# Two tables for the routed sums of a mixture-of-experts layer

## The edit

Each expert's first 96 product rows are added into acc_rows, its last 96 into a second table, acc2_rows, each half waiting only for the same half of the expert before. The second table begins with tanh(g) times the context's mean in three tiles of each batch and zeros in the fourth; for that the means are computed at the start of stage 1 and not at its end, and stored 16 times 256 KB. Stage 3 loads both tables (32 loads of 256 KB where there were 16) and adds them for all 16 tiles, where it added the means to 12. The means lie in the fourth weight buffer, so that expert's weights wait for the stores. The wait of layer 1's adds has a semaphore of its own, and some waits of stage 3 are narrower. The tables of words are new for stages 1 and 3.

```diff
-DVE_1 = "bqb stat.0.0 stat.0.1 stat.0.2 stat.0.3 eps.0 mask1 rsq.0 mask2 stat.1.0 ...
+DVE_1 = "bqb mask1 mask2 means.0 stat.0.0 stat.0.1 stat.0.2 stat.0.3 eps.0 rsq.0 stat.1.0 ...
-PE_1 = "qbias query flip.0.0 flip.0.1 ...
+PE_1 = "qbias mean.0 query flip.0.0 flip.0.1 mean.1 ...
-SP_3 = "loadx.0 loadx.1 small sdown loadx.3 hn3.0.0 ...
+SP_3 = "loadx.0 sdown small loadx.3 hn3.0.0 hn3.0.1 loadx.1 ...
...
+        ACC2 = nc.dram_tensor("acc2_rows", [ROWS, D], F32, kind="Internal").ap()
...
-        MN = [S(MN0 + 512 * i, D) for i in range(4)]
+        MN = [WR[3][:, 512 * i:512 * (i + 1)] for i in range(4)]
...
+        X2 = [S(MN0, 4, D), S(19456, 4, D), S(2048, 4, D), S(MN0, 4, D)]
...
                 elif kind == "mean":
-                    e.wait_ge(s_dve, dv("accx", 0, 3) if b == 0 else dv("means", b - 1))
-                    e.matmul(PB[1][:, :], CON[0:64, C_INV:C_INV + 128], CTX[0:64, b, :], ...
+                    e.wait_ge(l_ctx, 32)
+                    e.wait_ge(s_dve, dv("mask2") if b == 0 else dv("means", b - 1))
+                    e.matmul(PB[7][:, :], CON[0:64, C_INV:C_INV + 128], CTX[0:64, b, :], ...
...
                 elif kind == "turnl":
                     e.wait_ge(l_lb, 16)
-                    e.wait_ge(s_dve, dv("means", 3))
+                    e.wait_ge(s_dve, dv("accx", 0, 3))
...
                 elif kind == "addm":
-                    e.wait_ge(l_xb[b], 64)
+                    e.wait_ge(l_xb[b], 128)
                     for i in range(4):
-                        tensor(xr[b][:, i, :], xr[b][:, i, :], MN[TILES[4 * b + i] // 4], ALU.add)
+                        tensor(xr[b][:, i, :], xr[b][:, i, :], X2[b][:, i, :], ALU.add)
...
                 elif kind == "add":
                     if b == 0:
                         stores_landed(e, l_acc)
-                    else:
-                        e.wait_ge(l_add[0], 16 * b)
-                        e.wait_ge(l_add[1], 16 * b)
+                        e.wait_ge(l_acc2, 256)
                     for h in range(2):
+                        if b:
+                            e.wait_ge(l_add[h], 16 * b)
                         if h == 0:
                             e.wait_ge(s_act, av("yout", b))
                         else:
                             e.wait_ge(s_dve, dv("yout", b))
...
-                        e.indirect_dma_start(ACC, off, YS[(2 * b + h) % 4], None, compute_op=ALU.add).then_inc(l_add[h], 16)
+                        e.indirect_dma_start((ACC, ACC2)[h], off, YS[(2 * b + h) % 4], None, compute_op=ALU.add).then_inc(l_add[h], 16)
...
+                elif kind == "acc2":
+                    e.wait_ge(s_dve, dv("means", b))
+                    for i in range(3):
+                        e.dma_start(ACC2[tile_of(b, i), :], MN[b]).then_inc(l_acc2, 16)
+                    e.dma_start(ACC2[tile_of(b, 3), :], a["zero"][0:128, :]).then_inc(l_acc2, 16)
...
                     for j in range(4):
                         e.dma_start(xr[b][:, j, :], ACC[tile1_of(b, j), :]).then_inc(l_xb[b], 16)
+                        e.dma_start(X2[b][:, j, :], ACC2[tile1_of(b, j), :]).then_inc(l_xb[b], 16)
```

More of the change, by code:

```diff
@@ L53, in constants @@
     return c, l0, l1
-PE_1 = "qbias query flip.0.0 flip.0.1 flip.0.2 flip.0.3 match.0 flip.1.0 flip.1.1 matcht.0 flip.1.2 flip.1.3 match.1 flip.2.0 flip.2.1 matcht.1 wturn.0 flip.2.2 mix.0.0 mix.0.1 flip.2.3 mix.0.2 mix.0.3 match.2 matcht.2 wturn.1 mix.1.0 flipb.0.0 mix.1.1 flipb.0.1 mix.1.2 flipb.0.2 flipb.0.3 mix.1.3 route.0 routet.0 wturn.2 mix.2.0 mix.2.1 flipb.1.0 flipb.1.1 flipb.1.2 flipb.1.3 route.1 count.0 mix.2.2 routet.1 gate.0.0 mix.2.3 upp.0.0 flip.3.0 flip.3.1 flipb.2.0 flipb.2.1 flip.3.2 flip.3.3 count.1 match.3 upp.0.1 matcht.3 flipb.2.2 flipb.2.3 upp.1.0 route.2 wturn.3 gate.0.1 mix.3.0 routet.2 mix.3.1 mix.3.2 gate.1.0 mix.3.3 flipb.3.0 flipb.3.1 count.2 flipb.3.2 flipb.3.3 route.3 routet.3 down1.0.0 down1.0.1 gate.1.1 down1.0.2 gate.2.0 down1.0.3 count.3 upp.1.1 upp.2.0 mean.0 down1.1.0 gate.2.1 down1.1.1 down1.1.2 down1.1.3 mean.1 upp.2.1 mean.2 down1.2.0 down1.2.1 down1.2.2 down1.2.3 mean.3 turnl turn.0"
@@ L58 @@
-ACT_1 = "tanh rlog.0 msb norm.0.0 norm.0.1 turn1.0.0 turn1.0.1 norm.0.2 norm.0.3 turn1.0.2 turn1.0.3 rlog.1 norm.1.0 norm.1.1 matchc.0 turn1.1.0 rlog.2 turn1.1.1 norm.1.2 norm.1.3 turn1.1.2 turn1.1.3 norm.2.0 norm.2.1 pexp.0 matchc.1 norm.2.2 turn1.2.0 norm.2.3 wt.0 turn1.2.1 turn1.2.2 turn1.2.3 matchc.2 rlogb.0 pexp.1 wt.1 normb.0.0 normb.0.1 turn1b.0.0 turn1b.0.1 pexp.2 rlog.3 normb.0.2 normb.0.3 turn1b.0.2 turn1b.0.3 routec.0 soft1.0 wt.2 soft2.0 rlogb.1 soft3.0 normb.1.0 normb.1.1 turn1b.1.0 turn1b.1.1 normb.1.2 normb.1.3 turn1b.1.2 turn1b.1.3 routec.1 soft1.1 soft2.1 silu1.0.0 soft3.1 rlogb.2 norm.3.0 norm.3.1 norm.3.2 norm.3.3 normb.2.0 normb.2.1 turn1b.2.0 turn1b.2.1 turn1.3.0 turn1.3.1 turn1.3.2 turn1.3.3 normb.2.2 normb.2.3 matchc.3 turn1b.2.2 turn1b.2.3 pexp.3 routec.2 wt.3 silu1.0.1 soft1.2 soft2.2 soft3.2 silu1.1.0 rlogb.3 normb.3.0 normb.3.1 turn1b.3.0 turn1b.3.1 normb.3.2 normb.3.3 turn1b.3.2 turn1b.3.3 routec.3 soft1.3 soft2.3 soft3.3 silu1.1.1 silu1.2.0 silu1.2.1 turn.0"
@@ L59 @@
-DVE_1 = "bqb stat.0.0 stat.0.1 stat.0.2 stat.0.3 eps.0 mask1 rsq.0 mask2 stat.1.0 stat.1.1 stat.1.2 stat.1.3 eps.1 stat.2.0 stat.2.1 rsq.1 stat.2.2 stat.2.3 eps.2 stat.3.0 stat.3.1 score.0 rsq.2 top.0 pdif.0 stat.3.2 pair.0 score.1 top.1 xadd.0.0 xadd.0.1 statb.0.0 statb.0.1 xadd.0.2 statb.0.2 xadd.0.3 statb.0.3 epsb.0 pdif.1 stat.3.3 pair.1 rsqb.0 score.2 top.2 pdif.2 eps.3 xadd.1.0 statb.1.0 xadd.1.1 statb.1.1 xadd.1.2 xadd.1.3 statb.1.2 pair.2 statb.1.3 plus1.0 relu.0 epsb.1 plus3.0 rsqb.1 root0.0 rank.0 wts.0 xadd.2.0 statb.2.0 place.0 plus1.1 relu.1 xadd.2.1 statb.2.1 xadd.2.2 statb.2.2 plus3.1 xadd.2.3 statb.2.3 epsb.2 rsq.3 rsqb.2 root0.1 rank.1 mul.0.0 wts.1 place.1 score.3 top.3 pdif.3 pair.3 xadd.3.0 statb.3.0 relu.2 xadd.3.1 plus1.2 xadd.3.2 plus3.2 statb.3.1 statb.3.2 xadd.3.3 statb.3.3 epsb.3 root0.2 rsqb.3 rank.2 wts.2 place.2 mul.0.1 relu.3 plus1.3 mul.1.0 plus3.3 accx.0.0 accx.0.1 root0.3 rank.3 wts.3 place.3 accx.0.2 accx.0.3 mul.1.1 mul.2.0 means.0 accx.1.0 accx.1.1 accx.1.2 accx.1.3 means.1 mul.2.1 means.2 accx.2.0 accx.2.1 accx.2.2 accx.2.3 means.3 ids0 turn.0"
+PE_1 = "qbias mean.0 query flip.0.0 flip.0.1 mean.1 flip.0.2 flip.0.3 mean.2 match.0 flip.1.0 flip.1.1 matcht.0 flip.1.2 flip.1.3 match.1 wturn.0 mix.0.0 mix.0.1 flip.2.0 flip.2.1 matcht.1 mix.0.2 flip.2.2 flip.2.3 mix.0.3 match.2 matcht.2 flipb.0.0 wturn.1 mix.1.0 flipb.0.1 mix.1.1 mix.1.2 flipb.0.2 flipb.0.3 mix.1.3 route.0 routet.0 wturn.2 flipb.1.0 flipb.1.1 count.0 mix.2.0 flipb.1.2 flipb.1.3 mix.2.1 route.1 routet.1 mix.2.2 flip.3.0 mean.3 mix.2.3 flip.3.1 flip.3.2 flip.3.3 upp.0.0 match.3 flipb.2.0 matcht.3 flipb.2.1 gate.0.0 count.1 wturn.3 flipb.2.2 mix.3.0 mix.3.1 flipb.2.3 mix.3.2 route.2 mix.3.3 routet.2 flipb.3.0 gate.1.0 gate.0.1 count.2 upp.1.0 flipb.3.1 upp.0.1 flipb.3.2 flipb.3.3 route.3 routet.3 down1.0.0 down1.0.1 gate.2.0 count.3 gate.1.1 upp.1.1 upp.2.0 down1.1.0 down1.0.2 down1.1.1 gate.2.1 upp.2.1 down1.2.0 down1.0.3 down1.2.1 down1.1.2 down1.1.3 turnl down1.2.2 down1.2.3 turn.0"
@@ new lines @@
+ACT_1 = "tanh rlog.0 norm.0.0 norm.0.1 turn1.0.0 norm.0.2 turn1.0.1 msb norm.0.3 turn1.0.2 turn1.0.3 rlog.1 norm.1.0 norm.1.1 matchc.0 norm.1.2 norm.1.3 turn1.1.0 turn1.1.1 turn1.1.2 turn1.1.3 pexp.0 rlog.2 wt.0 matchc.1 norm.2.0 norm.2.1 turn1.2.0 norm.2.2 norm.2.3 turn1.2.1 rlogb.0 turn1.2.2 turn1.2.3 normb.0.0 pexp.1 matchc.2 turn1b.0.0 normb.0.1 wt.1 turn1b.0.1 normb.0.2 normb.0.3 turn1b.0.2 turn1b.0.3 routec.0 pexp.2 soft1.0 soft2.0 wt.2 rlogb.1 soft3.0 normb.1.0 normb.1.1 turn1b.1.0 turn1b.1.1 normb.1.2 normb.1.3 turn1b.1.2 rlog.3 turn1b.1.3 routec.1 soft1.1 norm.3.0 soft2.1 norm.3.1 turn1.3.0 norm.3.2 turn1.3.1 norm.3.3 rlogb.2 soft3.1 turn1.3.2 turn1.3.3 normb.2.0 matchc.3 normb.2.1 silu1.0.0 pexp.3 turn1b.2.0 turn1b.2.1 normb.2.2 wt.3 turn1b.2.2 normb.2.3 turn1b.2.3 routec.2 soft1.2 soft2.2 rlogb.3 soft3.2 normb.3.0 normb.3.1 turn1b.3.0 silu1.1.0 silu1.0.1 turn1b.3.1 normb.3.2 normb.3.3 turn1b.3.2 turn1b.3.3 routec.3 soft1.3 soft2.3 soft3.3 silu1.1.1 silu1.2.0 silu1.2.1 turn.0"
@@ new lines @@
```

(70 more changed lines are left out.)

## The computation

```python
# layer 0: x += tanh(g)*attention over 2 chosen sets; then
x = x + tanh(g_ffn[0]) * L0_ffn(layernorm(x))
#   32 experts, 6 per token, 192 slots each (CAP): h gathered into the slots,
#   y = (silu(xb @ w_gate) * (xb @ w_up)) @ w_down, weighted, summed back per token,
#   plus a shared expert
x = x + tanh(g_xattn[1]) * mha(layernorm(x), ctx, ctx)   # causal, 64 keys, 512 queries:
#   queries before the last 64 of a batch see only masked keys and get the mean of ctx
x = x + tanh(g_ffn[1]) * L1_ffn(layernorm(x))            # 8 experts, 2 per token
```

## The kernel as it stood

| | before |
|---|---|
| runs, us | 1184.35, 1185.07, 1202.12 (median 1185.07) |
| span of the profiled execution, us | 1199.4 |
| PE busy | 1063.8 us (89%) |
| DVE / ACT / POOL busy | 480.3 / 331.4 / 384.2 us |
| moved by DMA | 148.52 MB, mean 124 GB/s |
| stage 1 / 2 / 3 / 4 begin at | 0 / 249 / 570 / 864 us |

### One profiled run, no edit

One profiled execution on the slowest core, in us unless ns is written; L12 is line 12 of the kernel. 1 busy time (PEld: TensorE's weight loads), 2 busy tenths in 40 slices (PEclk: granted clock), 3 DMA queues, 4 the chain that ended last, 5 costly groups with the idle time before them and its releaser, 6 DMA issues.

```text
span 1199.4 us, 13046 instructions
## 1 busy us (share of the span) xinstructions
PE 1063.8 (89%) x4351; PEld 707.0 (59%) x4351; DVE 480.3 (40%) x1148; ACT 331.4 (28%) x529; POOL 384.2 (32%) x340
## 2 busy tenths in 40 slices
PE   5777969579979999999599999899799999999995
PEld 4333424168769888886276766656355566556553
DVE  5767687224324444432684756451111111111110
ACT  3444441023323443332223423211012221222221
POOL 0003767625444555553002002220023233233322
PEclk9867979879989999999899999999899999999998
DMA  9110111379989989984503104219822332333330
GB/s 329 77 53 23 32 36 45 97 266 258 249 267 277 248 240 249 245 198 59 194 18 41 66 9 45 36 37 293 364 37 55 71 62 51 66 68 57 58 71 8
DMA packets 52801, 148.52 MB, mean 124 GB/s; under 512 B 12244, under 2 KB 12628, under 8 KB 47297
## 3 DMA queue, kind: packets, MB, share of 16 engines
q1 hardware_dynamic: 24752, 81.09, 21.4%
q0 software_dynamic: 24160, 44.03, 19.2%
q10 hardware_dynamic: 3824, 22.57, 5.5%
HBM read 109.76 MB, written 41.08 MB: 126 GB/s over the span
## 4 chain that ended last, share of the span: by engine, by line
PE 64%; DMA 15%; DVE 8%; issue 4%; POOL 4%; ACT 3%; SPq 0%; ACTq 0%; POOLq 0%; DVEq 0%
PE pb L586 16%; PE pb L602 8%; DMA acc_rows<-big 7%; PE pb L456 6%; PE pb L559 6%; PE pb L315 5%; PE pb L317 5%; PE pb L316 5%; DMA big<-hn_rows,big 4%; PE pb L322 4%; PE pb L378 3%; DVE big L908 2%; POOL list_rows L1300 2%; DVE big L916 2%; POOL acc_rows L1331 2%
## 5 line engine op out<-in xcount | busy, mean ns | idle before, releaser
L586 PE MATMUL pb<-big 128*128 x624 | 193.7, 464 | 5.5 <-issue 5.5
L456 PE MATMUL pb<-big 128*128 128x192 f32 x1024 | 174.9, 330 | 2.1 <-ACT bigr L746 1.3
L456 PEld LDWEIGHTS pb<-big 128*128 128x128 f32 x1024 | 170.9, 193 | 6.1 <-issue 2.8
L586 PEld LDWEIGHTS pb<-big 128*128 128x128 f32 x624 | 116.7, 192 | 65.0 <-issue 8.0
L1331 POOL DMA_INDIRECT acc_rows<-big x64 | 95.9, 1498 | 138.8 <-DMA acc_rows<-big 47.8
L1300 POOL DMA_INDIRECT list_rows<-big x96 | 93.9, 978 | 139.0 <-DVE big L920 110.4
L315 PE MATMUL pb<-bigr 128*128 128x512 f32 (+2 forms) x320 | 132.2, 413 | 4.4 <-DVE bigr L908 3.5
L1358 POOL DMA_INDIRECT out<-big x39 | 61.8, 1585 | 207.3 <-ACT big L888 207.3
L316 PE MATMUL pb<-bigr 128*128 128x512 f32 (+2 forms) x320 | 127.5, 399 | 0.0
L317 PE MATMUL pb<-bigr 128*128 128x512 f32 (+2 forms) x320 | 127.3, 398 | 0.0
L916 DVE SCALAR_TENSOR_TENSOR big<-pb,big 128x512 f32<-128x512 f32 (+1 forms) x80 | 58.8, 735 | 143.4 <-PE pb L559 41.4
(11 more groups left out here) (124 smaller groups left out, 1160.7 us busy)
## 6 DMA issues: line engine op xcount, KB each, us to landing
big<-in_we SPq DMA_DIRECT2D x32, 1024.0 KB, 7.9
rawr<-in_we SPq DMA_DIRECT2D x32, 512.0 KB, 4.3
big<-in_we ACTq DMA_DIRECT2D x1, 8704.0 KB, 37.0
hn_rows<-big SPq DMA_DIRECT2D x32, 256.0 KB, 2.0
big<-in_we ACTq DMA_DIRECT2D x1, 6528.0 KB, 34.1
big<-in_x SPq DMA_DIRECT2D x4, 1024.0 KB, 15.4
acc_rows<-big SPq DMA_DIRECT2D x16, 256.0 KB, 4.7
big<-acc_rows SPq DMA_DIRECT2D x16, 256.0 KB, 4.3
```

Source lines behind the costliest of these rows:

```text
L456: r = e.matmul(ps[:, m * CAP:(m + 1) * CAP], WR[b % 4][:, at_:at_ + 128], XT[b % 2][:, k, :], start=(k == 0), stop=(k == 3))
L586: r = e.matmul(ps[:, 0:I1], XT1[b % 2][:, k, :], W1[:, bass.ds(r0 + (q * 4 + k) * I1, I1)], start=(k == 0), stop=(k == 3))
```

## Measured

Slower: a run takes 0.81% more time than it did.

The changed kernel takes 1203.68 us, median of 19 runs (1198.14 to 1208.06). The kernel before, timed beside it, takes 1195.45 us (19 runs, 1184.35 to 1202.12). The ratio is 1.0081 with a 95% interval of 1.0053 to 1.0110: slower by some 0.8%, where about 1.4% faster was forecast. The profiled execution of the kernel before was its longest run (1202.12 us), that of the changed kernel one of its shorter ones (1200.88 us), so the spans of the two traces are equal (1199.4 and 1199.0 us) although the medians are 8.2 us apart; stages are compared with that in mind. Every ratio to the kernel before is taken over the runs within 1.5% of the fastest of their kernel; beside the first four experiments, all on one chip, that kernel's 25 runs spread from 1184.56 to 1216.27 us (median 1203.28), so ratio and medians can differ there.

A forecast was written before the change was run, and what follows sets the result against it. With the adds' wait loop at about 8 us, TensorE (8.64 us an expert) and transfers (about 8.7) were to bound the expert stage. 18 less 3 gave 15 to 17 us less: 1169 us, range 1155 to 1186.

The forecast's parts named there:

- the step that failed: Stage 1 head: means before first statistics need the context; first transposes some 5 us later, 2 to 5 reaching the end.
- The gain in the expert stage: Layer 0 expert stage: 8.9 to 9.1 us an expert where it took 9.62, a gain of 16 to 22 us.
- The wait that was priced: GpSimd's wait for both halves of the previous add, 5.25 us; some 0.98 us stall an expert, 30 us in all.
- a slower ending: Transfers bind the expert stage, nothing gained, and routing is delayed by 8 us and more: about 1195 us; slower 0.06.
- the two terms: Doubled loads at layer 1's start cost about 2 us; the shorter tail of the adds gives as much back.

The follow-up runs named there:

- the first four experiments: Changed kernel, head put back: 1198.54 us; two tables, old order, means among routing: 1189.58; changed kernel, adds awaiting both halves: 1223.10; kernel before, head held up: 1210.48.

## Looking back

### Why the prediction was wrong

The main cause: the change put the four means, which had ended before the last list scatters of stage 1, at the head of the stage and among its routing, and reordered the stage with them; the routing then ended 17.2 us later. With two tables kept, but the means and the order of stage 1 as in the kernel before, the kernel took 1183.80 us where the changed kernel on the same chip took 1204.84, and its first expert began at 250.96 us, not at 270.44. That loss of 19 to 21 us outweighs the gain of the narrower wait. The forecast had put 2 to 5 us for it: that is the step that failed.

**The gain in the expert stage: right in kind, high in size.** Forecast were 8.9 to 9.1 us an expert and 16 to 22 us won. The trace shows 9.14, down from 9.62, and 15.1 us. GpSimd's idle time before adds that ended with an earlier add's landing fell from 47.8 us to 6.4. With each add of the changed kernel given both waits again it was 38.1 us, in the trace of a long run (1229.41 us). The forecast's step was that the time between the two halves of an add falls out of the loop of waits, so that TensorE's 8.64 us an expert bind. It held: TensorE is busy all of the time from 460 to 500 us (37.29 of 40 us before), though some stretches still stall on gathers. The size was read from one trace whose execution took 1202.12 us, while the two other runs known then took 1184 to 1185. The wait that was priced varies from run to run: in a second trace of the same adds (the kernel before with only the start of stage 1 held up) they landed in a median of 5.4 us, where the first trace has 7.0, and an expert took 9.38 us. Against that the gain is 0.24 us an expert, 7.5 us in all. The kernel with the means at the end agrees: its expert stage is 17.9 us shorter than in that one long trace (280.4 and 298.4 us), but its median is only 9.1 us below the kernel before's (1183.80 and 1192.88 on one chip). A stall taken from a trace that stands 17 us above the median then known is no price for that median. The base was off too: the forecast counted down from 1185.07 us, the median of three runs, where 19 runs gave 1195.45. That is 10.4 of the 34.7 us between the 1169 forecast and the 1203.68 measured.

**The page on accumulating transfers.** The Trainium skill, "DMA: Bandwidth & Descriptors", section "Rules for kernel authors", says that an accumulating transfer reads its destination and writes it later with nothing holding the bytes in between. No run here tried adds without a wait; the two tables keep one chain of waits each, and that was enough. An add's row of 1.46 us is its issue only: from issue to landing the adds took a median of 7.0 us before and 4.9 us after. That agrees with the Trainium skill's "Perfetto Trace Analysis", section "DMA Instruction — SWDGE (GPSIMD)", by which the profiled interval ends with the descriptors and not with the data.

**The head of stage 1: the step that failed.** The forecast let the first transposes come some 5 us later, as the means stand ahead of the first statistics and need the context's load, and 2 to 5 us of that reach the end. They came 11.6 us later. Three rows of VectorE and TensorE in the changed kernel make that up:

```profile
22.96 2.07 PE L423 MATMUL pb<-big 64*128 64x512 f32 x2 [10.70 <-DMA big<-in_ctx]
...
25.07 0.75 DVE L913 TENSOR_SCALAR big<-pb,big 128x512 f32<-128x512 f32 x1 [5.36 <-PE pb L423]
25.93 0.69 DVE L903 BATCH_NORM_STATS2 big<-big 128x6 f32<-128x512 f32 x1
```

The context lands at 22.96 us: its load runs from 5.50 us on beside all the others, in a window of 30 us with a share of 0.98. Then come 2.07 us for the mean and 0.75 us for its scaling, and only then the first statistics, at 25.93 us. Before, they ran from 10.37 us on, while VectorE waited for the mask's table anyway:

```profile
10.37 0.69 DVE L902 BATCH_NORM_STATS2 big<-big 128x6 f32<-128x512 f32 x1
...
15.10 0.17 DVE L920 CAST big<-big 128x16 f32<-128x16 int32 x1 [0.78 <-DMA big<-in_itok]
```

The forecast had the wait but no landing time for the context, and did not see that the statistics lost a free slot of 4 us. It had named a slower ending, about 1195 us, by transfers that bind the expert stage and a routing 8 us late; the routing came 17.2 us late, but the expert stage did gain, so that is not how it came about.

**How much of it reaches the end: most.** The stage's end is a chain of one batch's routing after another, and the last batch's list scatters on GpSimd. In the kernel before, with nothing changed but the head held up by 8.5 us, the load of the lists came 11.3 us later and the kernel was 1.19% slower (0.56 to 1.82). In the changed kernel with the first batch's statistics alone put back ahead of the masks and means, the first transposes came 12 us earlier and the first up products 8.4 us earlier than in a trace with the changed stage 1 on the same chip, and the time was 1198.54 us.

**What was not priced at all: the means among the routing, and the rest of the order.** Before, the means stood beside GpSimd's last scatters, which ended later; the last scatter starts 4.8 us after the last mean's scaling does:

```profile
227.64 0.75 DVE L912 TENSOR_SCALAR big<-pb,big 128x512 f32<-128x512 f32 x1
...
232.40 0.96 POOL L1300 DMA_INDIRECT list_rows<-big  x1 [0.30 <-issue]
```

The forecast counted nothing won by their removal from there, which was right, and their work in the new place as nothing but a wait, which was wrong. In the old order, with the means and their stores put among the routing and the head left alone, the first up products came at 258.27 us against 250.96 with the means at the end: 7.3 us. With the changed kernel's head alone put back they came at 262.18 us, against 267.50 to 270.57 in the three traces with the changed stage 1: the head is worth 5.3 to 8.4 us, 8.4 on the same chip. Between the two (262.18 and 258.27) lie 3.9 us for the rest of the new order. The three steps add up to the whole by the way they are taken, 16.5 to 19.6 us, so their sum proves nothing; each rests on single traces, some of two chips. By the start of the last list scatter the whole is 15.0 us (250.89 with the changed stage 1, 235.89 with the means at its end, on one chip). The other 4.7 us are a longer wait from there to the load of the lists (9.1 and 4.4 us), and why it is longer stays open. How the 3.9 us divide among the many moved steps was not tried; in the changed kernel shared-expert products and stores of acc_rows stand behind the last scatters, and the first down weights are loaded only at 268.90 us.

**Stage 3: about right.** The forecast had 2 us lost by the doubled loads and as much won in the shorter tail, without a working for either. The part behind the last up products took 317.2 us, before 320.6; the two terms were not measured apart.

### What to carry to other kernels

Before work is moved, ask what it stood in the shadow of: four small products that had ended before the list scatters did, moved into the chain that sets the end of their stage, cost 19 to 21 us of this kernel, together with the new order that came with them. A step put ahead of a chain on an engine that works in order costs the wait for its own inputs and not only its own duration: here 22.96 us until the context landed, for a product of 2.07 us. And where the runs of a kernel spread by 18 us, a stall read from one trace should be priced against the time of that trace, not against the median.

### What the runs showed of the hardware

The same mean product (64x128 by 64x512) took 2.07 us at 22.96 us, after TensorE had been idle for 10.70 us, and 1.12 us at 198.39 us in the kernel before, amid dense products; the granted clock reads 1.00 in both stretches. The longer one fits the lower of the two levels, 1.2 and 2.4 GHz, and the column did not show it there. Eight transposes of the changed kernel (L325) likewise took 2.00 us at 32.54 us and 1.09 at 45.21.

```profile
198.39 1.12 PE L421 MATMUL pb<-big 64*128 64x512 f32 x2 [1.85 <-DVE big L916]
```

The kernel with the narrower wait is also the steadier one: its 19 runs lie within 9.9 us, those of the kernel before, beside it, within 17.8 us. The adds of the one-table kernel themselves landed in a median of 7.0 us in one trace and 5.4 in another, with two tables in 4.9 and 5.0.
